# The last five iterations of a fused transformer kernel get a written-out order, split waits and four groups of identity matmuls

## What was changed

The iterations of the pipeline stop after number 18. The last five iterations and the end are written out as one list for each engine, with a table of banks of their own. The waits on the masked scores are by halves. The first feed-forward product and the query and key projections are in two parts, one of the high halves and one with the low half of the activations, and the second feed-forward product is in two parts, one for each pair of hidden tiles. Matmuls on the identity stand in four places: `warm(5, "QP", O1)`, `warm(3, "AT", O1)`, `keep_warm(5, 6)` and `keep_warm(7, 6)`; three older groups of 2, 7 and 5 are gone. The three blocks for the two owned blocks are staggered instead of in lockstep, with statistics buffers and semaphores of their own. In all iterations, the small constant of the attention's denominator is added by ScalarE in its copy instead of by an operation of VectorE. The lists of ScalarE, VectorE and GpSimd are written out in the same way and are not shown.

```diff
+L0, L1, L2, L3, P0, P1, O0, O1 = range(TASKS - 2 * NBLK, TASKS)
 INPUTS = range(-NBLK, 0)
-ITERATIONS = range(-1, TASKS)
+LAST = 19
+ITERATIONS = range(-1, LAST)
...
+END = [("AVM", L2, (4, 5)), ("HT", L1, (6,)), ("KT", L3, (7,)), ("T", L2, (4,)), ("SC0", L3, (0, 1, 2, 3)), 
+       ("XD", L0, (6,)), ("AT", L2, (4,)), ("W1a", L1, (5,)), ("W1b", L1, (7,)), ("WO", L2, (4,)), 
...
+       ("W2", O1, (5,))]
...
+                def warm(n, step, t):
+
+                    claim(pe, step, t, slice(0, 1))
+                    keep_warm(n, banks_of(step, t)[0])
...
-                def attend_chunks(t):
+                def attend_chunks(t, halves=range(2)):
...
-                    pe.wait_ge(scores_masked, 4 * nth(t))
-                    for f in range(2):
+                    for f in halves:
+                        claim(pe, "AVM", t, slice(f, f + 1))
+                        pe.wait_ge(scores_masked, 4 * nth(t) - 2 + 2 * f)
...
-                    ins.then_inc(chunks_done, 1)
+                    if f == 1:
+                        ins.then_inc(chunks_done, 1)
...
+                    pe.wait_ge(xh_ready, fed(t - NBLK))
+                    for n, w in enumerate((WQH, WQL)):
+                        nc.tensor.matmul(half(step, t), w[:, l % 2, col:col + D], XH[:, buf, :], start=(n == 0), stop=False)
...
+                def project_low(t, step, col):
+                    l, buf = t // NBLK, t % 2
                     pe.wait_ge(xl_ready, fed(t - NBLK))
-                    for n, (w, xp) in enumerate(((WQH, XH), (WQH, XL), (WQL, XH))):
-                        ins = nc.tensor.matmul(half(step, t), w[:, l % 2, col:col + D], xp[:, buf, :],
-                                               start=(n == 0), stop=(n == 2))
-                    fill(step, t, ins)
+                    fill(step, t, nc.tensor.matmul(half(step, t), WQH[:, l % 2, col:col + D], XL[:, buf, :],
+                                                   start=False, stop=True))
...
                 def first_product(t, step, tiles):
+
                     l, buf = t // NBLK, t % 2
                     claim(pe, step, t)
-                    pe.wait_ge(hf_lo, nth(t))
+                    pe.wait_ge(hf_hi, nth(t))
                     pe.wait_ge(wf_lo, l + 1)
                     for i, f in enumerate(tiles):
-                        for n, (w, h) in enumerate(((WFH, HFH), (WFH, HFL), (WFL, HFH))):
-                            ins = nc.tensor.matmul(half(step, t, i), w[:, l % 2, 128 * f:128 * f + 128], h[:, buf, :],
-                                                   start=(n == 0), stop=(n == 2))
+                        for n, w in enumerate((WFH, WFL)):
+                            nc.tensor.matmul(half(step, t, i), w[:, l % 2, 128 * f:128 * f + 128], HFH[:, buf, :],
+                                             start=(i == 0 and n == 0), stop=False, skip_group_check=True)
+
+                def first_product_low(t, step, tiles):
+                    l, buf = t // NBLK, t % 2
+                    pe.wait_ge(hf_lo, nth(t))
+                    for i, f in enumerate(tiles):
+                        ins = nc.tensor.matmul(half(step, t, i), WFH[:, l % 2, 128 * f:128 * f + 128], HFL[:, buf, :],
+                                               start=False, stop=True, skip_group_check=True)
                     fill(step, t, ins)
 
...
+                def second_product(t, step, tiles):
+
+                    l, first = t // NBLK, step == "W1b"
+                    if first:
+                        claim(pe, "W2", t)
+                        weights_here(pe, ffn_in, l)
+                    emptied(pe, step, t)
+                    for s in range(CPT):
+                        for f in tiles:
                             ins = nc.tensor.matmul(chunks("W2", t)[:, s, :], Y[:, t % 2, f, CH * s:CH * s + CH],
-                                                   WD[:, l, f, :], start=(f == 0), stop=(f == FT - 1))
-                    fill("W2", t, ins)
+                                                   WD[:, l, f, :], start=(first and s == 0 and f == tiles[0]),
+                                                   stop=(not first and f == tiles[-1]), skip_group_check=True)
+                    if not first:
+                        fill("W2", t, ins)
...
                 def end():
-                    attend_chunks(O1)
+                    attend_chunks(L2, (0,))
+                    attend_chunks(L2, (1,))
+                    attend_state(L2)
+                    h1_by_feature(L1)
+                    keys_by_token(L3)
+                    attention_by_token(L2)
+                    scores(L3, 0)
+                    x_by_feature(L0)
...
+                    first_product(L1, "W1a", (0, 1))
+                    first_product(L1, "W1b", (2, 3))
+                    out_projection(L2)
+                    first_product_low(L1, "W1b", (2, 3))
+                    first_product_low(L1, "W1a", (0, 1))
...
+                    second_product(L1, "W1a", (0, 1))
+                    attend_chunks(L3, (0,))
+                    key_values(L3)
+                    attend_chunks(L3, (1,))
+                    attend_state(L3)
...
+                    second_product(L3, "W1b", (2, 3))
+                    x_by_feature(L2)
+                    second_product(L3, "W1a", (0, 1))
+                    keys_by_token(P1)
+                    project(O0, "QP", 0)
+                    project(O0, "KP", D)
+                    project_low(O0, "KP", D)
+                    project_low(O0, "QP", 0)
+                    values(P1)
+                    warm(5, "QP", O1)
+                    x_by_feature(L3)
+                    logits(O0)
+                    values(O0)
+                    project(O1, "QP", 0)
+                    project_low(O1, "QP", 0)
+                    project(O1, "KP", D)
+                    project_low(O1, "KP", D)
...
+                    scores(O0, 0)
+                    keys_by_token(O0)
+                    logits(O1)
+                    scores(O0, 1)
+                    attend_chunks(O0, (0,))
+                    key_values(O0)
+                    scores(O1, 0)
+                    attend_chunks(O0, (1,))
+                    attend_state(O0)
+                    values(O1)
+                    attention_by_token(O0)
+                    scores(O1, 1)
+                    attention_by_feature(O0)
+                    keys_by_token(O1)
...
                     h1_by_feature(O0)
-                    attend_state(O1)
-                    attention_by_token(O1)
+                    warm(3, "AT", O1)
+                    attention_by_feature(O1)
                     first_product(O0, "W1b", (2, 3))
-                    lora_b_by_rank()
-                    attention_by_feature(O1)
+                    out_projection(O1)
                     first_product(O0, "W1a", (0, 1))
-                    out_projection(O1)
-                    lora_weights(0, 4)
-                    second_product(O0)
+                    first_product_low(O0, "W1b", (2, 3))
+                    second_weight_rows()
+                    first_product_low(O0, "W1a", (0, 1))
+                    second_product(O0, "W1b", (2, 3))
                     h1_by_feature(O1)
+                    second_product(O0, "W1a", (0, 1))
                     first_product(O1, "W1b", (2, 3))
                     first_product(O1, "W1a", (0, 1))
-                    lora_weights(4, NW)
-                    keep_warm(2, WEIGHT_ROWS_BANK)
-                    second_product(O1)
-                    pe.wait_ge(we_ready, 2)
-                    pe.wait_ge(qb_in, 16)
-                    pe.wait_ge(qbs_ready, 1)
-                    second_weight_rows()
-                    for p in range(OWN):
-                        add_row(L_1[0], QB[:, 0, :], p)
+                    first_product_low(O1, "W1b", (2, 3))
+                    first_product_low(O1, "W1a", (0, 1))
+                    lora_weights(1)
+                    second_product(O1, "W1b", (2, 3))
+                    second_product(O1, "W1a", (0, 1))
+                    lora_weights(0)
+                    folded_weights()
+                    banks_free(0)
                     add_row(L_1[1], QB[:, 2, :], 0)
-                    emptied(pe, "W2", O0)
-                    folded_weights()
-                    for p in range(OWN):
-                        add_row(SUM, QBS[:, :], p)
-                        add_row(L_1[2], QB[:, 4, :], p)
-                    emptied(pe, "W2", O1)
+                    add_row(SUM, QBS[:, :], 0)
+                    banks_free(1)
+                    add_row(SUM, QBS[:, :], 1)
+                    add_row(L_1[0], QB[:, 0, :], 1)
+                    add_row(L_1[0], QB[:, 0, :], 0)
+                    h_feat(0)
+                    add_row(L_1[2], QB[:, 4, :], 0)
+                    lora_first(0, 0)
+                    lora_first(1, 0)
+                    add_row(L_1[2], QB[:, 4, :], 1)
+                    keep_warm(5, 6)
```

(190 more changed lines are left out.)

442 lines of the change are left out of this document (294 added, 148 removed).

## The program it belongs to

```python
x = x + _layernorm(_L0_attn_ref(_layernorm(x), Wq, ..., be2))      # six layers
x = x + _layernorm(_L0_ffn_ref(_layernorm(x), q, scales, ...))     # three blocks

# a layer
Qp, Kp = _favor_phi(q, omega[l]), _favor_phi(k, omega[l])   # exp(+-u - nrm)
a = _causal_linear_attention(Qp, Kp, v)                     # chunks of 128, running state
a = einsum('bsd,de->bse', a, Wo[l]) + bo[l]
h1 = _layer_norm(out + a, g1[l], be1[l])
y = relu(h1 @ W1[l] + bf1[l]) @ W2[l] + bf2[l]
out = _layer_norm(h1 + y, g2[l], be2[l])

# a block: w = (q/7.5 - 1) * scale, linear(x) = x @ w.T + bias + (x @ la.T) @ lb.T
y = gelu(layernorm(linear_0(h)) * gamma + beta)
h = linear_1(y) + h
```

## Where the time went without the edit

| | before |
|---|---|
| median of the timed runs | 368.28 us |
| the profiled execution | 368.37 us, span 366.6 us on its slowest core (360.5 to 366.6 us) |
| TensorE (PE) busy | 339.9 us, 93% |
| VectorE (DVE), ScalarE (ACT), GpSimd (POOL) busy | 247.5, 216.5, 157.1 us |
| chain that ended last | PE 86%, DVE 5%, issue 4%, ACT 2%, POOL 2% |

### One profiled run, no edit

How to read it: one execution, slowest core, us unless ns; L and a number is a source line. 1 busy time by engine, 2 the same in 40 slices (tenths; PEclk the granted TensorE clock), 3 DMA queues, 4 the chain that set the end, 5 groups by cost and what they waited for, 6 DMA issues and landing times.

```text
span 366.6 us, 15370 instructions; the slowest of 8 cores (360.5 to 366.6 us)
## 1 busy us (share of the span) xinstructions
PE 339.9 (93%) x6455; PEld 285.9 (78%) x6455; DVE 247.5 (68%) x585; ACT 216.5 (59%) x463; POOL 157.1 (43%) x237
## 2 busy tenths in 40 slices
PE   7888999999999999999999999999978797879994
PEld 7666888888888888888888888888757565769983
DVE  5649677887787787768877887787552638244265
ACT  2545876687667767766876687678446442521041
POOL 4504554554466336644554654366444300331123
PEclk9999999999999999999999999999998668966599
DMA  6021101022000101010210012100200000000000
GB/s 200 6 52 40 61 4 32 2 62 62 4 2 30 62 14 49 4 32 2 62 61 4 3 33 59 52 12 3 72 2 2 0 4 2 2 0 0 3 0 30
DMA packets 4393, 10.28 MB, mean 28 GB/s; under 512 B 637, under 2 KB 1989, under 8 KB 4326
## 3 DMA queue, kind: packets, MB, share of 16 engines
q1 hardware_dynamic: 3794, 8.94, 7.9%
q10 hardware_dynamic: 532, 0.37, 0.5%
HBM read 9.04 MB, written 0.26 MB: 25 GB/s over the span
## 4 chain that ended last, share of the span: by engine, by line
PE 86%; DVE 5%; issue 4%; ACT 2%; POOL 2%; DVEq 0%; POOLq 0%; ACTq 0%
PE banks L486 12%; PE banks L621 12%; PE banks L457 10%; PE banks L609 9%; PE banks L552 7%; PE banks L567 7%; PE banks L560 6%; PE banks L533 4%; PE banks L505 3%; PE banks L585 3%; PE banks L441 3%; PE banks L576 2%; PE banks L521 2%; DVE scores_masked L1159 2%; PE banks L744 2%
## 5 line engine op out<-in xcount | busy, mean ns | idle before, releaser
L1159 DVE TENSOR_TENSOR scores_masked<-banks,causal 128x1024 f32<-128x1024 f32 x88 | 103.5, 1218 | 27.0 <-PE banks L457 26.7
L1465 POOL TENSOR_TENSOR ln_rstd<-ln_var_eps,minus_half 128x2 f32<-128x2 f32 x22 | 15.4, 701 | 89.3 <-DVE ln_var_eps L1182 89.2
L486 PE MATMUL banks<-scores_masked,v_padded 128*32 128x128 f32 x1408 | 46.6, 284 | 0.6 <-issue 0.3
L621 PE MATMUL banks<-w_ffn,ff_feat 128*128 128x128 f32 x352 | 45.8, 286 | 0.0
L457 PE MATMUL banks<-phi_q_by_parity,phi_k 32*64 32x128 f32 (+1 forms) x1408 | 42.9, 338 | 2.9 <-DVE scores_masked L1159 1.7
L621 PEld LDWEIGHTS banks<-w_ffn,ff_feat 128*128 128x128 f32 x352 | 43.9, 202 | 0.1
L895 ACT ACTIVATE lines_squares<-banks,b_qk 128x256 f32<-128x256 f32 x92 | 36.3, 477 | 10.0 <-PE banks L533 10.0
L486 PEld LDWEIGHTS banks<-scores_masked,v_padded 128*32 128x32 f32 x1408 | 40.0, 114 | 1.9 <-issue 1.0
L971 ACT ACTIVATE ff_feat<-banks,tables_by_feature 128x256 f32<-128x256 f32 x88 | 36.9, 475 | 6.7 <-PE banks L609 5.3
L457 PEld LDWEIGHTS banks<-phi_q_by_parity,phi_k 32*64 32x64 f32 x1408 | 27.7, 133 | 14.6 <-issue 4.5
L912 ACT ACTIVATE phi_q<-banks 128x512 f32<-128x512 f32 x22 | 13.2, 598 | 39.1 <-PE banks L552 39.1
(11 more groups left out here) (152 smaller groups left out, 764.3 us busy)
## 6 DMA issues: line engine op xcount, KB each, us to landing
w_ffn<-packed_w_ffn SPq DMA_DIRECT2D x6, 512.0 KB, 4.3
layer_rows<-packed_layer_rows SPq DMA_DIRECT2D x5, 512.0 KB, 3.8
w_attn<-packed_w_attn SPq DMA_DIRECT2D x5, 256.0 KB, 2.7
x_in_tok<-x SPq DMA_DIRECT2D x4, 128.0 KB, 4.6
q_int<-packed_q_int SPq DMA_DIRECT2D x1, 384.0 KB, 3.4
layer_rows<-packed_layer_rows SPq DMA_DIRECT2D x1, 320.0 KB, 5.7
out<-x_tok SPq DMA_DIRECT2D x2, 128.0 KB, 1.8
layer_rows<-packed_layer_rows ACTq DMA_DIRECT2D x1, 192.0 KB, 5.1
```

The lines of the kernel that those rows point to most:

```text
L486: ins = nc.tensor.matmul(attn_bank(f)[to:to + 32, CH * s:CH * s + CH], VP[:, buf, s, 8 * f + 2 * g + par, :], SM[:, f, g, 1 - s, :, par, : ...
L621: ins = nc.tensor.matmul(chunks("W2", t)[:, s, :], Y[:, t % 2, f, CH * s:CH * s + CH], WD[:, l, f, :], start=(f == 0), stop=(f == FT - 1))
L1159: nc.vector.tensor_tensor(SM[:, f, 2 * pair:2 * pair + 2].rearrange("p g s h a i -> p g s (h a i)"), by_chunk_, MASK[:, :, :, :, :].rearra ...
```

## Measured

New time over old: 0.9641, so faster.

The changed kernel takes 355.18 us (median of 4 runs, 353.93 to 374.92) beside 368.03 us for the kernel before on the same chip. The ratio is 0.9641, with a 95% interval of 0.9597 to 0.9685, so it is 3.6% faster. The run of 374.92 us was a disturbed one and is left out of the ratio.

The account below looks back on a forecast made before the run. TensorE was taken as full at the full clock up to about 260 us, so the change acts on the last 119 us. The terms 4 + 2 + 4 + 1 = 11 us took 368.3 to about 357 us, range 350 to 364.

Parts of the forecast that it names:

- Half of the holes between 270 and 300 us filled: From 270 to 300 us, neighbouring tasks' feed-forward parts and projections fill half of TensorE's 7.1 us of holes: about 4 us.
- The fuller stretches and the identity matmuls give back clock: After the holes, where the clock falls, fuller stretches and identity matmuls give back part of the slow stretch: about 2 us.
- The first block's h is transposed sooner after it is ready: In the tail, the first block's transposes go ahead of most bias rows and identity matmuls: 4 of 5.3 us.
- Weight preparation off the feed-forward path and the staggered blocks: Feed-forward path and final blocks: moved weight preparation and stagger give about 1 us; the second block's chain still ends the kernel.
- The rival: One misplaced VectorE or ScalarE step stalls TensorE, clock at 0.50 for longer: about 373 us; chance 0.06 for slower by over 0.5%.

## Review

### Why the prediction was right in its time and wrong about the tail

The time of 357 us (range 350 to 364) was forecast from 368.3 us, and 355.2 us was measured. The sum came out, but not by its terms.

The main cause of the measured gain is the new order of the last five iterations and of the feed-forward parts together with the split waits. With the new order and the waits made whole again, the kernel took 367.6 us, only 0.2% below the 368 us of before. With the split waits, but the last five iterations in the steady order, it took 362.9 us. The stretch between the attention products of L2 and O1 shows the two parts apart. On the slowest core of each, it took 60.8 us before the change, 59.8 us with the split waits in the steady order, 57.4 us with the new order and whole waits, and 50.5 us with both. TensorE is idle in it for 10.2, 10.2, 11.3 and 5.8 us. So only both together remove holes; what the order gives there without the split waits comes with the clock (0.97 instead of 0.85). At an equal clock of 0.97, on core 1, both together shortened the stretch from 56.4 to 50.7 us. The order moves the holes away from where they were and the split waits keep them from opening again before the moved products. Of the waits' share of 12.3 us, the halves of the scores are 5.3 us; the other 7.0 us go to the high and low parts and the tile pairs.

- Half of the holes between 270 and 300 us filled, 4 us: right for the stretch between the two attention products, whose idle time fell by 4.4 us. Between 270 and 300 us themselves the holes fell from 7.1 to 4.8 us.
- The fuller stretches and the identity matmuls give back clock, 2 us: right in its direction, too small in its size. The pipeline stretch on the slowest core has 5.8 us less of busy time at a clock of 1.00 instead of 0.85. The feed-forward stretch, from the attention product of O1 to the end of its second feed-forward product, went from 26.3 to 16.8 us, of which about 2.6 us are clock. As a check, identity matmuls in the holes of the old order raised the clock in these two stretches from 0.85 to 0.96 and from 0.77 to 0.89 and gave 5.4 us (363.0 us). The credit for the clock does not go to the identity matmuls of the change, as the prediction partly had it: without its four groups the kernel took 354.1 us, the same, with the clock still at 1.00 up to 315 us. The Trainium skill, page "TensorE: Matmul & The Clock Gate", section "HAM oscillation — how this bites in real kernels", says that waits between bursts of matmuls let the clock fall, so that the next burst starts slow, and that a restructured loop keeps it up. The trace of the slowest core agrees: 0.50 from 290 to 300 us before, after holes that sum to 5.9 us in the 20 us ahead, and 1.00 there after. But the sum of the holes does not decide it: core 1 of the kernel before had 8.6 us of holes from 270 to 300 us at a clock of 1.00, and the new order with whole waits had 11.3 us of holes in its stretch at 0.97. What in the new order holds the clock stays open.
- The first block's h is transposed sooner after it is ready, 4 us: this step failed. The wait grew from 5.3 us to 6.4 us. Of what stood ahead of the transposes, the identity matmuls (3.3 us before) are gone, but the new list still has 20 of the 32 records of bias-row matmuls there (4.6 us at the low clock), where the prediction had most of them behind. It also has the folded weights there, with two holes of 0.7 and 0.8 us, which end with ScalarE's copies of the last weight products and of the folded weights. The whole tail from the end of the feed-forward part grew from 32.0 to 38.1 us instead of shrinking.
- Weight preparation off the feed-forward path and the staggered blocks, 1 us: mis-sized, and the two parts have opposite signs. The feed-forward stretch lost 9.5 us: about 3.9 us of weight products and identity matmuls that left it (3.3 + 3.7 us before, two groups of 1.56 us after), 2.9 us of holes (3.1 to 0.2 us), and the rest clock. But 3.3 us of weight products stand in the tail from 313.96 us on, where 1.5 us stood before, so this is partly a shift. With the blocks in lockstep again the kernel took 351.9 us: the stagger gives nothing and may cost about 2 us, which is not clear of the noise. The second block's chain of 19.9 us ends the kernel as the joint one of 20.7 us did before, and it starts late: its transposes come 18.2 us after the end of the feed-forward part, and came 11.3 us after it before the change.

That the sum came out is luck in good part, as the errors nearly cancel. The first two stretches became 19.7 us shorter, where the terms for them had about 7 us, and the tail became 6.1 us longer, where the term for it had 4 us less: 12.7 us too little gain against 10.1 us too much.

The rival, a misplaced step that stalls TensorE and brings 373 us, was not what happened. But two things lie near it. With whole waits the same order has a wait of 2.6 us in one place. And in the changed kernel VectorE waits 8.2 us in front of the second block's h, which is ready at 329.23 us, where with the blocks in lockstep it is ready at 320.86 us. What moving that one step would give was not measured; its transposes also stand behind bias rows and the five identity matmuls on TensorE.

### What to carry to other kernels

Reordering an in-order engine's list and splitting its waits are one change: measured apart, either may seem worth little, as here 0.2% for the order without the split waits. Look by stretches too: that 0.2% was 9.3 us won in two stretches and 9.0 us lost in the tail. Where an engine's clock falls after holes, fill the holes with real work first. Identity matmuls gave 5.4 us in the old order and nothing in the new one. Compare cores of an equal clock, because the slowest core before and after may differ in it. Cut both traces at the same events, because a term that is right in one stretch may be paid back in the next, like the weight products here.

### What was not expected of the hardware

TensorE can stay at its lower clock, and even fall to it, while it is busy without a break. These are short windows of the changed kernel's core 0, in the tail.

```profile
317.00:320.00 3.00, 1.45 (x7) 1.03 (x6) 2.71 (x10) 0.98 (x2) 0.86 (x2) 0.55 0.00 0
320.00:325.00 5.00, 5.00 (x22) 4.78 (x23) 0.00 (x0) 0.00 (x0) 0.69 (x1) 0.50 0.02 5
325.00:330.00 5.00, 5.00 (x21) 4.10 (x20) 1.56 (x6) 0.75 (x2) 0.71 (x1) 0.50 0.00 0
330.00:333.00 3.00, 3.00 (x15) 3.00 (x15) 0.28 (x1) 0.00 (x0) 0.00 (x0) 0.50 0.00 0
333.00:336.00 3.00, 2.95 (x17) 2.31 (x17) 0.60 (x2) 1.31 (x3) 0.48 (x1) 0.77 0.00 0
336.00:340.00 4.00, 3.82 (x28) 3.19 (x27) 2.55 (x8) 1.60 (x3) 0.90 (x2) 1.00 0.01 2
```

After 1.55 us of idle time between 317 and 320 us the clock is at 0.50, that is 1.2 GHz of 2.4, and it stays there from 320 to 333 us with TensorE busy for 13.00 of 13 us. For about half of that time (4.60 + 1.15 + 1.15 us in the chain that ended last) it runs the bias rows, matmuls that read a single partition (L811). From 336 us on it is at 1.00 again, after five identity matmuls (ten records) and the second block's transposes (four records), which end at 333.3 us.

The kernel before shows the fall itself. These are windows of its core 5, where TensorE is busy without a break from 325.97 to 351 us:

```profile
328.00:334.00 6.00, 6.00 (x25) 5.33 (x25) 1.15 (x5) 0.91 (x3) 0.72 (x2) 0.50 0.00 0
335.00:337.00 2.00, 2.00 (x16) 1.76 (x16) 1.93 (x9) 0.39 (x1) 0.72 (x1) 1.00 0.00 0
338.00:347.00 9.00, 9.00 (x42) 8.57 (x41) 3.12 (x12) 0.39 (x1) 2.13 (x3) 0.50 0.01 3
348.00:350.00 2.00, 2.00 (x19) 1.90 (x18) 1.30 (x5) 0.99 (x3) 0.85 (x2) 1.00 0.00 0
```

The clock rises from 0.50 to 1.00 and falls back to 0.50 with no idle time in between. The 0.50 from 328 to 334 us came after a hole of 1.96 us that ended at 325.97 us, with no bias rows ahead of it. From 335.94 to 337.44 us, just ahead of the fall, TensorE ran bias rows (12 records); it is at 1.00 again after seven identity matmuls and the transposes of both blocks. The Trainium skill, page "TensorE: Matmul & The Clock Gate", section "What's actually happening", has the clock in two states, idle or cold at 1.2 GHz and busy or warm at 2.4 GHz. The two levels agree with the trace; that a busy engine is at the upper one does not hold in these stretches, and the measurement decides. That the rows are the reason was not tried: no run replaced them.
